# Attention sums in another order, and VectorE's work moved in the MLP slot and the first step

### What is the reference?

```python
h = _layernorm(x) * (1 + ca) + sa                  # ca, sa, ga, ... : one row per sequence
# attention layer on h: F = 64 features, causal linear attention
x_norm = layer_norm(h, ln1_w, ln1_b)
Q = elu(linear(x_norm, q)) + 1; K = elu(linear(x_norm, k)) + 1; V = linear(x_norm, v)
# token by token: KV += k v^T; Ks += k; out = (q KV) / (q . Ks + eps)
x1 = h + linear(attn, o)
f  = gelu(linear(layer_norm(x1, ln2_w, ln2_b), f1))       # 512 wide
x  = x + ga * (x1 + linear(f, f2))
# mixture layer: 16 experts of width 64, 4 chosen out of 2 of 4 groups, and a shared expert
h2 = _layernorm(x) * (1 + cb) + sb
scores = sigmoid(h2 @ gate_w.T); comb = scores of the chosen 4, else 0
y = sum_e comb_e * ((silu(h2 w1_e) * (h2 w3_e)) @ w2_e) + shared expert
x = x + gb * y
```

### What does the change do?

In each tile's sums TensorE now does scores times values, then queries times state, then keys times values. VectorE adds `kv` to `state` behind the division and `x1` in every tile, where it did so ahead of them in the first three, and TensorE waits for that addition (`state_sum`) before it writes the bank again. In the iterations with a c, the statistics of the first norm's output `h` (`p_stats`) move from the end of the iteration into slot 6, and GpSimd's inverse deviation for them into slot 9; the down products of hidden units 4 and 5 both stand in slot 6; the low half `u2lo` of q = 0 goes ahead of a hidden product in slot 5; the second half of the statistics of `X` moves from slot 9 to slot 8, and their aggregation ahead of the hidden product of slot 9. In the first iteration `m_u` is done whole in slot 9, `m_h` of q = 0 in slot 11 and of q = 1 at the end.

```diff
--- before.py
+++ after.py
@@ -264,6 +264,8 @@
                 return {2: (0,), 4: (1,), 5: (2, 3)}.get(n, ())
             if n < MLP_SLOT:
                 return {3: (0,), 4: (1, 2), 5: (3,)}.get(n, ())
+            if c != LAST and n <= MLP_SLOT + 1:
+                return (4, 5) if n == MLP_SLOT else ()
             return (n - 2,)
 
         def w3_bank(n):
@@ -474,11 +476,10 @@
                         pe.wait_ge(combF_ready, s)
                 elif s:
                     pe.wait_ge(x1_ready, TILES * s + t)
+                    pe.wait_ge(state_sum, TILES * s + t)
                 elif t >= 2:
                     pe.wait_ge(x1_ready, t - 1)
-                for q in range(2):
-                    rows = slice(F * q, F * q + F)
-                    pe.matmul(kv[rows, :], kt[:, t, rows], v1[:, q, t, :], start=True, stop=True)
+                    pe.wait_ge(state_sum, t - 1)
                 pe.wait_ge(sc_ready, TILES * s + t + 1)
                 cols = slice(t * P, (t + 1) * P)
                 for q in range(2):
@@ -487,7 +488,10 @@
                     pe.wait_ge(state_sum, TILES * s + t)
                 for q in range(2):
                     rows = slice(F * q, F * q + F)
-                    last = pe.matmul(nums[:, q, :], qT[rows, cols], state[rows, :], start=False, stop=True)
+                    pe.matmul(nums[:, q, :], qT[rows, cols], state[rows, :], start=False, stop=True)
+                for q in range(2):
+                    rows = slice(F * q, F * q + F)
+                    last = pe.matmul(kv[rows, :], kt[:, t, rows], v1[:, q, t, :], start=True, stop=True)
                 last.then_inc(num_ps, 1)
 
             def a_transpose2(s, q):
@@ -967,11 +971,13 @@
                             inv_std("x", m)
                     if s is not None and n == 9:
                         inv_std("X", s)
+                        if m is not None and c is not None:
+                            inv_std("h", m)
                     if s is not None and n == 16:
                         a_h2lo(s, 0)
                     if c is not None and n == (3 if c == LAST else 1):
                         a_h2lo(c, 1)
-                if m is not None:
+                if m is not None and c is None:
                     inv_std("h", m)
 
             iterations(iteration)
@@ -1013,10 +1019,10 @@
                     last.then_inc(st_done["x"], 1)
 
 
-            def m_u(m, halves=(0, 1)):
+            def m_u(m):
 
                 dve.wait_ge(mv_done["x"], m + 1)
-                for q in halves:
+                for q in range(2):
                     for t in range(TILES):
                         k = q * TILES + t
                         last = dve.scalar_tensor_tensor(out=u[:, q, t, :], in0=xa[:, q, t, :], scalar=mv["x"][:, k, 0:1],
@@ -1090,8 +1096,6 @@
                 if t:
                     dve.wait_ge(state_sum, n - 1)
 
-                if t < TILES - 1:
-                    dve.tensor_tensor(state[:, :], state[:, :], kv, ALU.add).then_inc(state_sum, 1)
                 dve.tensor_scalar(den[:, t % 2, :], nums[:, :, D], ATTN_EPS, None, ALU.add).then_inc(den_ready, 1)
                 dve.wait_ge(den_ready, n)
                 dve.reciprocal(rden[:, t % 2, :], den[:, t % 2, :]).then_inc(rden_ready, 1)
@@ -1100,7 +1104,9 @@
                     last = dve.scalar_tensor_tensor(out=x1[:, q, t, :], in0=nums[:, q, 0:D], scalar=rden[:, t % 2, q:q + 1],
                                                     in1=hb[:, q, t, :], op0=ALU.mult, op1=ALU.add)
                 last.then_inc(x1_ready, 1)
-                if t == TILES - 1:
+                if t < TILES - 1:
+                    dve.tensor_tensor(state[:, :], state[:, :], kv, ALU.add).then_inc(state_sum, 1)
+                else:
                     dve.tensor_tensor(state[:, :], state[:, :], kv, ALU.add).then_inc(state_sum, 1)
                     dve.wait_ge(state_sum, n)
 
@@ -1364,6 +1370,8 @@
                         if c is not None and m is not None:
                             m_h(m, 0)
                             m_h(m, 1)
+                            p_stats(m, 0)
+                            p_stats(m, 1)
                     links = list(range(*route_slots.get(n, (0, 0)))) if s is not None else []
                     if n == 2 * ALLU - 1:
                         while len(links) > 1:
@@ -1373,19 +1381,21 @@
                         c_hidden(c, n - 1)
                     if c is not None and 1 <= n < 2 * ALLU:
                         c_gu(c, n)
+                    if s is not None and n == 8:
+                        a_stats3(s, 1)
+                    if s is not None and n == 9:
+                        aggregate("X", s)
                     if s is not None and 1 <= n < TILES - 1 and c is not None:
                         a_mask(s, n + 1)
                     if links:
                         a_route(s, links.pop(0))
                     if s is not None and n == 5:
                         a_u2hi(s, 0)
+                        a_u2lo(s, 0)
                     if c is not None and (LATE if c != LAST else LATE + 1) <= n < 2 * ALLU:
                         c_hidden(c, n)
                     for link in links:
                         a_route(s, link)
-                    if s is not None and n == 9:
-                        a_stats3(s, 1)
-                        aggregate("X", s)
                     if m is not None and n == MLP_SLOT and c is None:
                         aggregate("x", m)
                     if s is not None and n < TILES:
@@ -1399,15 +1409,12 @@
                             m_u(p)
                     if c is not None and n == (LATE - 1 if c != LAST else LATE):
                         c_hidden(c, n - LATE + 1)
-                    if c is None and n == MLP_SLOT:
-                        m_u(m, (0,))
                     if p is not None and n == 4 and c is not None:
                         p_v(p, 0)
                         p_v(p, 1)
                     if s is not None and n == 4:
                         a_norm2(s)
                     if s is not None and n == 5:
-                        a_u2lo(s, 0)
                         a_u2hi(s, 1)
                         a_u2lo(s, 1)
                     if s is not None and n == 7:
@@ -1418,8 +1425,7 @@
                         p_elu(p, 0)
                         p_elu(p, 1)
                     if c is None and n == 9:
-                        m_u(m, (1,))
-                        m_h(m, 0)
+                        m_u(m)
                     if s is not None and n == 10:
                         a_norm3(s)
                     if c is None and n == 11:
@@ -1427,7 +1433,7 @@
                         p_elu(p, 1)
                         p_v(p, 0)
                         p_v(p, 1)
-                        m_h(m, 1)
+                        m_h(m, 0)
                     if c is not None and n == 12:
                         c_out(c, 0)
                     if p is not None and n == 18:
@@ -1436,7 +1442,8 @@
                         c_gu(s, 0)
                 if p is not None:
                     a_mask(p, 1)
-                if m is not None:
+                if m is not None and c is None:
+                    m_h(m, 1)
                     p_stats(m, 0)
                     p_stats(m, 1)
                 if c is not None:
```

### What does the profiler show before the change?

One profiled execution on the slowest core, in us unless ns is written; L12 is line 12 of the kernel. 1 busy time (PEld: TensorE's weight loads), 2 busy tenths in 40 slices (PEclk: granted clock), 3 DMA queues, 4 the chain that ended last, 5 costly groups with the idle time before them and its releaser, 6 DMA issues.

```text
span 664.2 us, 8704 instructions
## 1 busy us (share of the span) xinstructions
PE 609.5 (92%) x2624; PEld 397.2 (60%) x2624; DVE 483.5 (73%) x1635; ACT 288.9 (43%) x499; POOL 168.3 (25%) x202
## 2 busy tenths in 40 slices
PE   6669799989998999989999899989999898989997
PEld 4445666656655666656666656556666565656564
DVE  6889978678876878677885778778854678167554
ACT  4504635542474345542455444642455332532331
POOL 2446323421252023410243113510260202210000
PEclk9758779999999999989999999999999899899999
DMA  8210053100721047000641027110631017100451
GB/s 228 50 32 1 33 164 125 32 16 12 243 86 32 17 134 203 17 16 21 195 138 33 17 77 221 41 32 17 193 112 33 16 36 227 44 32 16 148 158 33
DMA packets 51135, 54.46 MB, mean 82 GB/s; under 512 B 6352, under 2 KB 32912, under 8 KB 51088
## 3 DMA queue, kind: packets, MB, share of 16 engines
q1 hardware_dynamic: 51088, 53.90, 26.6%
HBM read 44.96 MB, written 4.72 MB: 75 GB/s over the span
## 4 chain that ended last, share of the span: by engine, by line
PE 62%; DVE 13%; ACT 10%; POOL 7%; issue 4%; POOLq 0%; DVEq 0%; ACTq 0%
PE psCY L581 15%; PE psAB L385 8%; PE psR L523 7%; PE psAB L386 7%; PE psAB L387 7%; ACT un L702 3%; POOL rstd_X L891 2%; PE psR L539 2%; PE psR L485 2%; PE psCY L387 2%; POOL rstd_h L891 2%; PE psCY L386 2%; PE psCY L385 2%; PE psP L428 2%; DVE st_h L991 1%
## 5 line engine op out<-in xcount | busy, mean ns | idle before, releaser
L581 PE MATMUL psCY<-hid,w 128*128 128x512 f32 (+1 forms) x288 | 149.6, 612 | 0.9 <-DVE hid L1240 0.8
L800 ACT ACTIVATE g<-psAB 128x512 f32<-128x512 f32 x128 | 76.0, 594 | 154.0 <-PE psAB L387 151.4
L1231 DVE TENSOR_TENSOR gu<-g,cbuf 128x512 f32<-128x512 f32 x104 | 71.2, 685 | 88.5 <-ACT g L800 88.1
L385 PE MATMUL psAB<-h_h,w_h 128*128 128x512 f32 x200 | 113.6, 568 | 5.1 <-ACT g L800 5.1
L386 PE MATMUL psAB<-h_h,w_l 128*128 128x512 f32 x200 | 80.3, 401 | 0.0
L387 PE MATMUL psAB<-h_l,w_h 128*128 128x512 f32 x200 | 80.2, 401 | 0.0
L523 PE MATMUL psR<-gf,f 128*128 128x512 f32 x128 | 64.0, 591 | 0.0
L581 PEld LDWEIGHTS psCY<-hid,w 128*128 128x128 f32 (+1 forms) x288 | 50.2, 190 | 22.9 <-issue 13.2
L758 ACT ACTIVATE gf<-psAB,f1bias 128x512 f32<-128x512 f32 x64 | 43.1, 686 | 39.9 <-PE psAB L387 33.4
L385 PEld LDWEIGHTS psAB<-h_h,w_h 128*128 128x128 f32 x200 | 38.9, 195 | 36.0 <-issue 21.7
L918 POOL TENSOR_TENSOR h_l<-h2T,h_h 128x512 fp32r<-128x512 f32 x16 | 20.6, 1286 | 123.9 <-ACT h_h L777 123.9
(11 more groups left out here) (218 smaller groups left out, 1166.6 us busy)
## 6 DMA issues: line engine op xcount, KB each, us to landing
cbuf<-comb_rows SPq DMA_DIRECT2D x256, 128.0 KB, 3.0
xa<-in_x SPq DMA_DIRECT2D x16, 256.0 KB, 3.4
xb<-in_x SPq DMA_DIRECT2D x16, 256.0 KB, 5.1
Xo<-X SPq DMA_DIRECT2D x8, 512.0 KB, 3.9
out<-o SPq DMA_DIRECT2D x16, 256.0 KB, 2.3
X<-in_w1T SPq DMA_DIRECT2D x1, 512.0 KB, 4.9
Xo<-in_w3T SPq DMA_DIRECT2D x1, 512.0 KB, 5.7
w<-in_w2T SPq DMA_DIRECT2D x1, 512.0 KB, 6.4
```

The source lines that it names most:

```text
L385: pe.matmul(out, w_h, x_h, start=start, stop=False)
L581: pe.matmul(psY[:, :], w2[rows, uu, :], hid[rows, (2 * ALLU * c + n) % HIDS, :], start=(n % ALLU == 0), stop=(n % ALLU == ALLU - 1)).then_ ...
L800: act.activation(g[:, n % 2, :], psA[:, :], ACT.Silu).then_inc(silu_done, 1)
L1231: dve.tensor_tensor(gu[:, n % LATE, :], g[:, n % 2, :], cbuf[:, (UNITS * q + uu) % RING, :], ALU.mult).then_inc(gc_ready, 1)
```

### What were the times without the change?

| | before |
|---|---|
| median of 3 runs | 661.65 us (661.4 to 666.07) |
| profiled execution, its own time | 666.23 us |
| span of the profile | 664.2 us |
| mean granted TensorE clock | 0.956 |
| PE busy | 609.5 us (92%) |
| DVE busy | 483.5 us (73%) |
| ACT busy | 288.9 us (43%) |
| POOL busy | 168.3 us (25%) |
| chain that ended last | PE 62%; DVE 13%; ACT 10%; POOL 7%; issue 4% |

### Did it help?

The kernel now needs 2.7% less time.

The changed kernel takes 644.88 us (median of 4 runs, 644.25 to 645.89), against 662.34 us before (median of 4, 661.4 to 666.07): a ratio of 0.9728 with a 95% interval of 0.9687 to 0.9768.

A forecast was written before the change was run, and what follows sets the result against it. TensorE, busy 92% of the span, was taken to bound the kernel; 4.9 + 4.5 + 2.2 - 1.2 - 1.1 - 1.5 = 7.8 us off 661.65 us gave about 654 us, range 649 to 660 us.

The forecast's parts named there:

- statistics of X earlier, 7 times: TensorE's wait for the normalised X before its transposes: chain starts one hidden product (0.69 us) earlier, 7 times 0.7, 4.9 us gained.
- statistics of h earlier, 5 times: TensorE's 1.0 us wait at a step's boundary: h's normalisation starts at once, the wait goes, about 4.5 us in five boundaries.
- second down product beside GELU: TensorE's 0.36 us wait for GELU in six steps: filled by the second down product, 2.2 us gained.
- new order of the sums, but for the first step: Later steps' tiles: addition still ends about when x1 did; 0.1 us in a dozen tiles plus other shifts, 1.5 us lost.
- first step and the boundary behind it: First step: longer tile chain loses about 1.2 us; last m_h ahead of the statistics the boundary waits for loses 1.1 us.
- the losses: Charged against the gains: first step's tile chain 1.2 us, its last m_h 1.1 us, the other steps 1.5 us.

### Why was the prediction wrong?

**The main cause.** The kernel gained 17.5 us because two chains of small VectorE and GpSimd work, the statistics of X and those of h, now end before TensorE needs them. Moved alone in the kernel before, the statistics of X bring 651.55 us, 11.6 us less than the 663.15 us beside it; with those of h as well it is 645.63 us, and the whole change has 644.88 us. Put back in the changed kernel, the statistics of X cost 15.5 us and those of h 4.5 us. The prediction named both waits, and the direction was right. What failed is the size of its terms, in nearly every one.

An iteration of the pipeline (about 73 us, measured between two of ScalarE's copies into `combF`) shows what each part is worth:

| part | forecast | from the iterations |
|---|---|---|
| statistics of X earlier, 7 times | 4.9 us | 1.21 us each, 8.5 us |
| statistics of h earlier, 5 times | 4.5 us | 1.26 us each, 6.3 us |
| second down product beside GELU | 2.2 us | 0.24 us each, 1.2 us in five |
| new order of the sums, but for the first step | -1.5 us | 0.32 us each, 1.6 us won in five |
| first step and the boundary behind it | -2.3 us | a loss below 1 us |
| sum | 7.8 us | 17.6 us, less the last row |

The measured 17.5 us are this sum within 1 us. The largest errors are the losses, forecast at 3.8 us and not there on balance, and the chain of X, 3.6 us short.

**The chain of X was priced at 0.7 us a step; it was worth 1.2 us.** The prediction took only one VectorE instruction of 0.69 us, the expert's hidden product that the aggregation of X's statistics now overtakes. The iteration of the kernel before with this part alone moved takes 74.45 instead of 75.66 us, and TensorE's wait in it fell from 1.56 to 0.36 us. Rows of the kernel before, from VectorE's 64-row product in slot 8 on (start us, us):

```profile
283.55 0.69 DVE L1222 TENSOR_TENSOR hid<-psAB,g 64x512 f32<-64x512 f32 x1 [0.45 <-ACT g L802]
284.27 0.69 DVE L1231 TENSOR_TENSOR gu<-g,cbuf 128x512 f32<-128x512 f32 x1
...
285.61 0.86 DVE L991 BATCH_NORM_STATS2 st_X<-X 128x6 f32<-128x128 f32 x4
286.51 0.64 DVE L996 BATCH_NORM_AGGREGATE mv_X<-st_X 128x2 f32<-128x6 f32 x8
287.07 0.66 DVE L1231 TENSOR_TENSOR gu<-g,cbuf 128x512 f32<-128x512 f32 x1
287.23 0.56 POOL L888 TENSOR_TENSOR ve_X<-mv_X,eps 128x8 f32<-128x8 f32 x1 [8.48 <-DVE mv_X L996]
287.75 0.20 POOL L889 TENSOR_TENSOR negm_X<-mv_X,minus 128x8 f32<-128x8 f32 x1
```

The same in the changed kernel with the down product of hidden unit 5 put back, so that both kernels have it in slot 7:

```profile
278.47 0.69 DVE L1226 TENSOR_TENSOR hid<-psAB,g 64x512 f32<-64x512 f32 x1 [0.46 <-ACT g L804]
279.20 0.87 DVE L995 BATCH_NORM_STATS2 st_X<-X 128x6 f32<-128x128 f32 x4
...
279.98 0.68 DVE L1235 TENSOR_TENSOR gu<-g,cbuf 128x512 f32<-128x512 f32 x1
280.58 0.64 DVE L1000 BATCH_NORM_AGGREGATE mv_X<-st_X 128x2 f32<-128x6 f32 x8
281.25 0.69 DVE L1248 TENSOR_TENSOR hid<-psCY,gu 128x512 f32<-128x512 f32 x1
281.29 0.20 POOL L890 TENSOR_TENSOR ve_X<-mv_X,eps 128x8 f32<-128x8 f32 x1 [7.62 <-DVE mv_X L1000]
281.45 0.21 POOL L891 TENSOR_TENSOR negm_X<-mv_X,minus 128x8 f32<-128x8 f32 x1
```

The aggregation starts 2.96 us behind the 64-row product in the one and 2.11 us in the other, 0.85 us earlier. That is the overtaken product with its gap, 0.73 us, and 0.12 us from the instruction that follows the statistics: before, that is the aggregation, which reads them and starts 0.90 us behind their start; now it is the product of `g` and `cbuf`, 0.78 us behind it. The other 0.36 us is GpSimd's first addition, which took 0.56 us before and takes 0.20 us now (its next operation follows 0.52 us and 0.16 us behind its start). Before, it ran beside VectorE's product of `g` and `cbuf`, both in SBUF. Now it runs beside a product that reads one input from PSUM. Its duration was 0.56 us in seven iterations of the kernel before and 0.20 us in all seven of the changed one, and with the statistics of X moved alone it is 0.20 us too. The neighbour decides it, as far as the traces show: the same addition for the other norm still stands beside the product of `g` and `cbuf` in the changed kernel, seven times, and takes 0.56 us each time, while no such addition beside anything else took over 0.30 us:

```profile
468.02 0.66 DVE L1237 TENSOR_TENSOR gu<-g,cbuf 128x512 f32<-128x512 f32 x1
468.19 0.56 POOL L892 TENSOR_TENSOR ve_x<-mv_x,eps 128x8 f32<-128x8 f32 x1 [9.49 <-DVE mv_x L1002]
```

The Trainium skill, GPSIMD Engine Reference, section Specifications, says that GpSimd's SBUF interfaces are shared with VectorE, with contention for VectorE instructions that have two SBUF inputs; with the 0.56 and 0.20 us above, the traces agree.

**The clock was no term of the sum, and between the medians it is none.** With the X statistics put back in the changed kernel TensorE waits 1.99 us there, and the granted clock falls to half behind all seven of these waits: 13.6 us lost behind 100 us of the profile, against 3.5 us in the changed kernel. In the kernel before, the same waits were 1.56 us, and the fall came behind three of the seven and once in the last attention step; its profile lost 6.8 us. So of the 20.4 us between the two profiles 3.3 us are clock by this sum. But that execution of the kernel before took 666.23 us, 3.9 us above its median. The mean granted clock was 0.959 to 0.962 in the four executions of the changed kernel, and 0.954 to 0.969, median 0.964, in the 17 of the kernel before that were made beside the experiments: about 25 and 24 us of their spans. So the 17.5 us between the medians are waits and work. The clock bears on single parts: the statistics of X cost 15.5 us put back in the changed kernel and bring 11.6 us moved in the kernel before, where the waits alone make 8.5 and 8.4 us; the clock losses of the profiles differ by 10.1 and 6.8 us in these two pairs, more than enough for the rest. The Trainium skill, TensorE: Matmul & The Clock Gate, section Part 1: The HAM clock gate, says that the clock is set by how busy the array has been recently; the rows agree as far as they go, since each of the six falls between 100 us and TensorE's end in the profiles before and after begins within 2 us of the end of a wait.

**The boundary between iterations was right, and priced low.** The prediction gave 4.5 us in five boundaries for the earlier statistics of h. With them put back TensorE's wait for SiLU is there again, 1.01 us in each of five boundaries, the iteration is 1.26 us longer, 6.3 us in five, and the median 4.5 us higher.

**The GELU wait was wrongly credited with 2.2 us.** The second down product does fill it, but with that product put back the kernel took 643.65 us, no more than the changed one, and the iteration 0.24 us more. In the changed kernel TensorE has less left to do ahead of the wait for X and so waits 0.78 us there, where it waits 0.36 us with the product put back. The prediction counted two waits in one chain as if each could be won on its own.

**The losses were 3.8 us in the forecast; on balance there were none.** The prediction charged the first step 1.2 us for the longer chain of its tiles, 1.1 us for the half of `m_h` (VectorE's write of h) that now stands ahead of the h statistics, and the other steps 1.5 us. The first step's tiles did end 1.3 us later (`state` times `carry` starts at 44.44 instead of 43.14 us). But the first `combF` copy starts at 85.05 us against 85.00 us: TensorE had waited 2.59 us for X in that step and now waits 1.74 us. The other changes of the first step, `m_u` out of slot 6 among them, stand beside this; no run takes them apart. For the last `m_h` TensorE's wait for SiLU behind the first step tells most: 0.36 us, where the kernel before has none. The second `combF` copy starts at 159.68 us in the changed kernel, at 159.21 us in the kernel before with both statistics moved and at 158.81 us with those of X alone, so 0.5 to 0.9 us for the first step and its boundary against 2.3 us forecast; the clock ahead of 100 us differs by up to 1.7 us between these profiles, so this is rough. The charge of 1.5 us for the attention sums in the other steps had the wrong sign: with their old order the iteration is 0.32 us longer, and the median the same.

**What the change's name suggests is not what worked.** With the old order of sums the changed kernel took 644.62 us against 644.88 us; what the new one wins in the iterations, 1.6 us, it gives back for the most part in the first step, whose copy into `combF` starts 1.0 us later for it.

Left open is what decides whether a fall of the clock comes at all: waits of 1.56 us in the same place of the same kernel had one in three of seven iterations. The profile of the changed kernel has two falls in its last steps (3.5 us), one behind the attention step's wait of 1.55 us and one behind a wait of only 0.78 us for `y`, and that with the down product put back has none. Part of the differences of one or two microseconds between these medians comes from this.

### What carries over to other kernels?

Where TensorE is 92% busy, look for the two or three places where it waits for a chain of small operations on the slower engines, and move that chain's VectorE links ahead of work that nobody waits for; price it from start to start along the chain, with the GpSimd links, and not by the one instruction overtaken. Add the waits of one chain together only after asking which of them is still there when an earlier one is filled. A wait of 1.5 to 2 us ahead of short matmuls can cost another 1.7 us in the clock behind it (here 13.6 us over eight such falls), so the same cut can be worth nearly twice its length in one version of a kernel (15.5 us for 8.5 us of waits) and less in another (11.6 us for 8.4 us).

### What was not expected of the hardware?

- The granted clock halved behind a wait of 1.99 us in all seven iterations, within the first four transposes; behind 1.56 us in three of seven in the kernel before; behind 0.78 us in the same place in none of the seven in the changed kernel's profile.
- A GpSimd addition of 128x8 took 0.56 us beside a VectorE product of two SBUF tensors of 128x512, and 0.20 us beside one with an input in PSUM: in all seven iterations each, and seven more times beside the first kind in the changed kernel.
